# Interaction network on one core: the prologue's loads and first unit reordered, the diagonal term moved to the end of its sum, and zero matmuls ahead of the first real ones

### What is the reference?

```python
# x: (512, 64, 64) float32; W1, W2: (64, 4096); 64 features of 64 elements each
x0 = x[:, :, None, :]
h = x
xs = []
for W, b in ((W1, b1), (W2, b2)):
    z = (x0 * h[:, None, :, :]).reshape(b_, f0 * f0, d)
    h = relu(einsum('oc,bcd->bod', W, z) + b[None, :, None])
    xs.append(h)
pooled = sum(concatenate(xs, axis=1), axis=2)
return pooled @ Wfc.T + bfc
```

### What was edited?

The loads of group 0 are issued in the order in which unit 0 needs them, W1 is loaded and summed in two pieces, and unit 0 is made and multiplied chunk by chunk. The diagonal product now closes the sum of layer 1, in the prologue and in each step, and unit 0 opens it. The copies for the first three units of step 0 stand ahead of the first relu. All loads of group 1 and of W2 are issued before the diagonal loads of group 1. VectorE fills `h1` with zeros, and PE multiplies it four times before its first real matmul. In the diff `operand` copies are `fill`, and the waits for the loads of group 0's first four slots are split into one for each.

```diff
+WARM = 4
...
-            for slot in range(BLK + 1):
+
+            load_slot(0, 0, BLK)
+            load_slot(0, 0, 0)
+            sp.dma_start(w1s[:, 0:BLK, :], w1[:, 0:BLK, :]).then_inc(w1_loaded, DMA)
+            sp.dma_start(w1t_s[:, 0:BLK, :], w1t[:, 0:BLK, :]).then_inc(w1_loaded, DMA)
+            for slot in range(1, BLK):
                 load_slot(0, 0, slot)
-            sp.dma_start(w1s[:, :, :], w1).then_inc(w1_loaded, DMA)
-            sp.dma_start(w1t_s, w1t).then_inc(w1_loaded, DMA)
+            load_slot(0, 0, BLK + 1)
+            sp.dma_start(w1s[:, BLK:, :], w1[:, BLK:, :]).then_inc(w1_rest_loaded, DMA)
+            sp.dma_start(w1t_s[:, BLK:, :], w1t[:, BLK:, :]).then_inc(w1_rest_loaded, DMA)
+            for slot in range(BLK + 2, SLOTS):
+                load_slot(0, 0, slot)
             load_diag(0)
-            for slot in range(BLK + 1, SLOTS):
-                load_slot(0, 0, slot)
             sp.dma_start(bias_s[:, :], bias).then_inc(weights_loaded, DMA)
             sp.dma_start(wfc_s[:, :, :], wfc).then_inc(weights_loaded, DMA)
             sp.dma_start(bfc_s[:, :], bfc).then_inc(weights_loaded, DMA)
-            for slot in range(BLK + 1):
+            for slot in range(SLOTS):
                 load_slot(1, 1, slot)
+            sp.dma_start(w2s[:, :, :], w2).then_inc(w2_loaded, DMA)
             sp.wait_ge(zd_ready, 1)
             load_diag(1)
-            for slot in range(BLK + 1, SLOTS):
-                load_slot(1, 1, slot)
-            sp.dma_start(w2s[:, :, :], w2).then_inc(w2_loaded, DMA)
             load_h(0, 0, STORE_DMAS * DMA, None)
...
-            def layer1_end(g, s, parity, half):
-
-                act.wait_ge(z_used, number(s, ONE - 1) + 1)
-                if not (fixed(g) and g == 0):
+            def layer1_end(g, parity, half):
+
+                act.wait_ge(zd_used, g + 1)
+                if fixed(g) and g == 0:
+                    act.wait_ge(warm_used, 1)
+                else:
                     act.wait_ge(h1_stored, g * (STORE_DMAS * DMA))
...
-            layer1_end(0, -1, 0, 0)
...
+                        if fixed(s) and s == 0 and i == BLK - 2:
+                            layer1_end(0, 0, 0)
...
+            dve.memset(h1[:, :], 0.0).then_inc(warm_ready, 1)
+
             dve.wait_ge(w1_loaded, 2 * DMA)
-            dve.tensor_tensor(w1s[:, :, :], w1s[:, :, :], w1t_s, ALU.add).then_inc(w1_summed, 1)
-            dve.wait_ge(xa_loaded[0], BLK * SLOT_DMAS * DMA)
-            for i in range(ONE):
+            dve.tensor_tensor(w1s[:, 0:BLK, :], w1s[:, 0:BLK, :], w1t_s[:, 0:BLK, :], ALU.add
+                              ).then_inc(w1_summed, 1)
+            dve.wait_ge(operand_ready, 1)
+            many = chunks(0)
+            for a in range(many):
+                dve.wait_ge(x_first[a], SLOT_DMAS * DMA)
+                dve.tensor_tensor(z[:, 0, a, :], xs[:, 0, a, :], operand[0][:, :], ALU.mult
+                                  ).then_inc(zv_ready if a == many - 1 else zv_first, 1)
+            dve.wait_ge(w1_rest_loaded, 2 * DMA)
+            dve.tensor_tensor(w1s[:, BLK:, :], w1s[:, BLK:, :], w1t_s[:, BLK:, :], ALU.add
+                              ).then_inc(w1_summed, 1)
+            for i in range(1, ONE):
+                if i == RING - 1:
+                    dve.wait_ge(w1_summed, 2)
                 make(-1, i, 0)
...
-            diagonal(0)
-
-            pool.wait_ge(w1_summed, 1)
-            pool.wait_ge(xa_loaded[0], BLK * SLOT_DMAS * DMA)
             for b in range(BLK):
+                if b == 0:
+                    for a in range(chunks(0), BLK):
+                        pool.wait_ge(x_first[a], SLOT_DMAS * DMA)
+                if b == 1:
+                    for a in range(BLK):
+                        pool.wait_ge(x_first[a], SLOT_DMAS * DMA)
+                if b == RING - 1:
+
+                    pool.wait_ge(w1_summed, 2)
                 pool.wait_ge(xb_loaded[0][b], SLOT_DMAS * DMA)
                 make(-1, b, 0, BLK + b, 0)
+            diagonal(0)
 
             def step(s, parity, half):
-                if not is_last(s):
-                    diagonal(s + 1)
...
+                        if not is_last(s):
+                            diagonal(s + 1)
...
-                first, last = i == ONE, i in (ONE - 1, UNITS - 1)
-                pe.wait_ge(zv_ready, n + 1)
+                opens, closes = i in (0, ONE), i == UNITS - 1
+                very_first = fixed(n) and n == 0
+                if not very_first:
+                    pe.wait_ge(zv_ready, n + 1)
                 for a in range(BLK):
+                    if very_first and a < chunks(i) - 1:
+                        pe.wait_ge(zv_first, a + 1)
+                    elif very_first and a == chunks(i) - 1:
+                        pe.wait_ge(zv_ready, 1)
                     if a == chunks(i):
                         pe.wait_ge(zg_ready, n + 1)
                     mm = chunk(acc, weights[:, c * BLK + a], z[:, place, a, :],
-                               first and a == 0, last and a == BLK - 1)
+                               opens and a == 0, closes and a == BLK - 1)
                 mm.then_inc(z_used, 1)
 
             def diagonal(g):
                 pe.wait_ge(zd_ready, g + 1)
-                if not (fixed(g) and g == 0):
-                    pe.wait_ge(h1_ready, g)
-                chunk(acc1, w1s[0:DIAG, C1], zd[:, :], True, False).then_inc(zd_used, 1)
-
+                chunk(acc1, w1s[0:DIAG, C1], zd[:, :], False, True).then_inc(zd_used, 1)
+
+
+            pe.wait_ge(warm_ready, 1)
+            for n in range(WARM):
+                mm = pe.matmul(acc2[0:FEAT, :], h1[:, 0:FEAT], h1[:, :], start=True, stop=True)
+            mm.then_inc(warm_used, 1)
             pe.wait_ge(w1_summed, 1)
+            for i in range(ONE):
+                if i == 1:
+                    pe.wait_ge(w1_summed, 2)
+                use(-1, i)
             diagonal(0)
-            for i in range(ONE):
-                use(-1, i)
-            pe.wait_ge(w2_loaded, DMA)
 
             def step(s, parity, half):
-                if not is_last(s):
-                    diagonal(s + 1)
                 for i in range(first_unit(s), UNITS):
-                    if i == ONE and not (fixed(s) and s == 0):
-                        pe.wait_ge(h2_ready, s)
+                    if i == 0:
+
+                        pe.wait_ge(h1_ready, s + 1)
+                    if i == ONE:
+                        if not is_last(s):
+                            diagonal(s + 1)
+                        if fixed(s) and s == 0:
+                            pe.wait_ge(w2_loaded, DMA)
+                        else:
+                            pe.wait_ge(h2_ready, s)
                     use(s, i)
```

More of the change, by code:

```diff
@@ L133, in build @@
         w2_loaded = sem("w2_loaded")
+        w1_rest_loaded = sem("w1_rest_loaded")
+        x_first = [sem(f"x_first{a}") for a in range(BLK)]
         xa_loaded = [sem(f"xa_loaded{i}") for i in range(2)]
@@ L138, in build @@
         operand_ready = sem("operand_ready")
+        warm_ready = sem("warm_ready")
+        warm_used = sem("warm_used")
+        zv_first = sem("zv_first")
         zv_ready = sem("zv_ready")
@@ L205, in load_slot @@
             def load_slot(g, parity, slot):
-                loaded = xb_loaded[parity][slot - BLK] if slot >= BLK else xa_loaded[parity]
+                if slot >= BLK:
+                    loaded = xb_loaded[parity][slot - BLK]
+                else:
+                    loaded = x_first[slot] if fixed(g) and g == 0 else xa_loaded[parity]
                 sp.dma_start(xs[:, parity, slot, :], xp[g, slot]).then_inc(loaded, DMA)
@@ L332, in step @@
                         fill(s, i, BLK + i, 1 - parity)
+                        if fixed(s) and s == 0 and i == BLK - 2:
+                            layer1_end(0, 0, 0)
                         continue
-                    if i == ONE:
-                        act.wait_ge(xa_loaded[parity], (half + 1) * (BLK * SLOT_DMAS * DMA))
+                    if i == ONE and fixed(s) and s == 0:
+                        for a in range(BLK):
+                            act.wait_ge(x_first[a], SLOT_DMAS * DMA)
+                    elif i == ONE:
+                        act.wait_ge(xa_loaded[parity], (half + (1 if parity else 0))
+                                    * (BLK * SLOT_DMAS * DMA))
                     fill(s, i, i - ONE, parity)
@@ L339, in step @@
                     if i == ONE + BLK and not last:
-                        layer1_end(s + 1, s, 1 - parity, half + (1 if parity else 0))
+                        layer1_end(s + 1, 1 - parity, half + (1 if parity else 0))
             run(act, step)
@@ L382, in step @@
                     if i == 0:
-                        dve.wait_ge(xa_loaded[1 - parity],
-                                    (half + 1 + (1 if parity else 0)) * (BLK * SLOT_DMAS * DMA))
```

(22 more changed lines are left out.)

### Where does the old version spend its time?

How to read it: one execution, slowest core, us unless ns; L and a number is a source line. 1 busy time by engine, 2 the same in 40 slices (tenths; PEclk the granted TensorE clock), 3 DMA queues, 4 the chain that set the end, 5 groups by cost and what they waited for, 6 DMA issues and landing times.

```text
span 1390.2 us, 18950 instructions
## 1 busy us (share of the span) xinstructions
PE 1354.3 (97%) x6276; PEld 443.7 (32%) x6276; DVE 1161.8 (84%) x386; ACT 545.5 (39%) x1427; POOL 1183.9 (85%) x420
## 2 busy tenths in 40 slices
PE   4799999999999999999999999999999999999998
PEld 1233333333333333333333333333333333333332
DVE  3788988889888889877899888898888898888985
ACT  1434344334344344343343443443443443433422
POOL 5688988889888889888899888898888898888993
PEclk9899999999999999999999999999999999999999
DMA  9667556666666666566675566765666665666620
GB/s 337 167 170 189 180 163 176 175 176 199 172 167 176 161 196 193 172 158 172 164 200 178 161 175 159 199 192 173 180 169 163 195 188 162 165 178 167 191 72 1
DMA packets 58981, 240.95 MB, mean 173 GB/s; under 512 B 9686, under 2 KB 9686, under 8 KB 54742
## 3 DMA queue, kind: packets, MB, share of 16 engines
q1 hardware_dynamic: 51158, 228.69, 60.0%
q10 hardware_dynamic: 7808, 12.07, 2.6%
HBM read 228.66 MB, written 12.06 MB: 173 GB/s over the span
## 4 chain that ended last, share of the span: by engine, by line
PE 88%; DVE 4%; DMA 3%; issue 3%; ACT 1%; SPq 0%; ACTq 0%; POOL 0%; DVEq 0%; POOLq 0%
PE acc L445 88%; DVE z L370 4%; DMA hrep<-h_scratch 3%; SPq L219 0%; ACT h L315 0%; POOL zd L411 0%; ACT h L285 0%; ACTq L305 0%; SPq L208 0%; PE acc L487 0%; ACTq L303 0%; ACT operand L279 0%; DVE pooled L392 0%; ACT h L345 0%; ACT h L295 0%
## 5 line engine op out<-in xcount | busy, mean ns | idle before, releaser
L370 DVE TENSOR_TENSOR z<-hrep,operand 128x3072 f32<-128x3072 f32 (+1 forms) x256 | 771.4, 3082 | 166.8 <-DMA hrep<-h_scratch 149.4
L445 PE MATMUL acc<-z,w2s 128*64 128x512 f32 x4096 | 884.5, 592 | 3.8 <-ACT h L315 2.6
L403 POOL TENSOR_TENSOR z<-hrep,xs 128x1024 f32<-128x1024 f32 (+1 forms) x256 | 740.2, 2930 | 173.0 <-DMA hrep<-h_scratch 155.4
L279 ACT COPY operand<-xs 128x1024 f32<-128x1024 f32 x384 | 387.9, 1016 | 714.2 <-DVE z L370 452.3
L445 PEld LDWEIGHTS acc<-z,w2s 128*64 128x64 f32 x4096 | 288.6, 137 | 595.2 <-issue 574.4
L445 PE MATMUL acc<-z,w1s 128*64 128x512 f32 x2048 | 449.7, 597 | 7.8 <-DVE z L370 7.8
L370 DVE TENSOR_TENSOR z<-xs,operand 128x3072 f32<-128x3072 f32 (+1 forms) x128 | 390.6, 3084 | 35.9 <-ACT operand L279 27.0
L403 POOL TENSOR_TENSOR z<-xs 128x1024 f32<-128x1024 f32 (+1 forms) x128 | 370.2, 2927 | 0.0
L445 PEld LDWEIGHTS acc<-z,w1s 128*64 128x64 f32 x2048 | 145.8, 138 | 307.3 <-issue 286.9
L285 ACT ACTIVATE h<-h 128x64 f32<-128x64 f32 x256 | 61.7, 242 | 76.2 <-issue 76.2
L411 POOL TENSOR_TENSOR zd<-diag 96x1024 f32<-96x1024 f32 x32 | 76.2, 2380 | 16.9 <-DMA diag<-x 16.9
(11 more groups left out here) (6 smaller groups left out, 1.1 us busy)
## 6 DMA issues: line engine op xcount, KB each, us to landing
xs<-xp SPq DMA_DIRECT2D x256, 512.0 KB, 3.3
hrep<-h_scratch SPq DMA_DIRECT2D x32, 1680.0 KB
diag<-x SPq DMA_DIRECT2D x64, 256.0 KB, 12.7
diag<-x SPq DMA_DIRECT2D x64, 128.0 KB, 13.8
h_scratch<-h ACTq DMA_DIRECT2D x64, 128.0 KB
hrep<-h_scratch SPq DMA_DIRECT2D x32, 240.0 KB
hrep<-h_scratch SPq DMA_DIRECT2D x32, 128.0 KB
h_scratch<-h ACTq DMA_DIRECT2D x64, 56.0 KB
```

Of the source, the lines that this page charges most:

```text
L279: act.copy(operand[at(s, i)[1]][:, :], xs[:, x_parity, slot, :]).then_inc(operand_ready, 1)
L370: dve.tensor_tensor(z[:, place, 0:many, :], vectors(s, i, parity, 0, many), operand[buffer][:, :].unsqueeze(1).broadcast_to((P, many, W)), ...
L403: pool.tensor_tensor(z[:, place, lo:BLK, :], vectors(s, i, parity, lo, BLK), xs[:, x_parity, slot, :].unsqueeze(1).broadcast_to((P, BLK - ...
L445: mm = pe.matmul(acc[h * FEAT:(h + 1) * FEAT, :], weights[0:count], values[:, h * T:(h + 1) * T], start=first, stop=last)
```

### How long did it take before?

| what | value |
|---|---|
| median of three runs | 1391.35 us |
| the profiled execution's own time | 1392.05 us |
| its span | 1390.2 us |
| PE busy (matmul) | 1354.3 us, 97% |
| DVE busy | 1161.8 us, 84% |
| POOL busy | 1183.9 us, 85% |
| ACT busy | 545.5 us, 39% |
| mean granted clock | 0.996 of full speed |

### Faster or slower?

New time over old: 0.9966, so close to no change.

The changed kernel took 1387.8 us (median of nine runs), the kernel before beside it 1391.67 us. The ratio of the two is 0.9966, 95% interval 0.9954 to 0.9978: the medians are 3.9 us apart, the ratio stands for 4.7 us, and both are short of 0.5%. One of the nine runs of the changed kernel took 1610.61 us at a granted clock of 0.846, and the ratio leaves it out as a slow run. The profiled execution has a span of 1386.2 us, 4.0 us less than before.

The account below looks back on a forecast made before the run. PE was taken to bound the kernel once it runs, so only layer 2's start in group 0 counts. The sum was 1391.35 - 8.1 (earlier start) + 2.9 (lowered clock) = 1386.1 us, range 1381.5 to 1391.5 us.

Parts of the forecast that it names:

- That only the start of layer 2 counts: Loop after the prologue: PE bounds it, so it keeps its length; only when PE reaches group 0's layer 2 matters.
- Relu at 32.3 us: Prologue: the third copy can start near 31 us and the first relu near 32.3 us, instead of 37.12 us.
- by then layer 1 of group 0 is about done on PE: Prologue, at the first relu near 32.3 us: PE was taken to have about finished group 0's layer 1.
- 55.4 us forecast: Prologue: hrep at 52.1 us, then three VectorE chunks, so PE starts layer 2 at 55.4 us.
- From relu to hrep, 18.5 + 1.3 = 19.8 us: Prologue, first relu to landing of hrep: 18.5 us as before plus 1.3 us, so hrep lands at 52.1 us.
- the 1.3 us: Way from relu to hrep: 1.3 us added because W2 and the diagonal loads stand ahead in the queues.
- the 3.3 us forecast: Between hrep's landing and layer 2: VectorE makes three chunks at 1.1 us each.
- 2.9 us given back to the clock: After PE's wait of about 9 us for hrep: a lowered clock costs four units 2.9 us more.
- The zero matmuls gain nothing: Start of the prologue: they lie ahead of a stretch where PE waits for loads, so no gain.
- The rival, the diagonal exposed ahead of each relu: Each group's relu: half the diagonal's 1 us exposed in 31 steps, 1402 us; slower by over 0.5% had chance 0.05.
- the ring of four products: Loop: the ring of four was thought to hide the diagonal's 1 us between unit 3 and each group's relu.
- 8.1 us forecast for layer 2's start: End of the prologue: PE reaches layer 2 of group 0 at 55.4 us, 8.1 us earlier than before.

### Why was the prediction right, and where its steps missed?

**The time.** Forecast was a fall of 5.2 us, to 1386.1 us, with 1381.5 to 1391.5 us as the range. Measured was 1387.8 us against 1391.67 us (ratio 0.9966, interval 0.9954 to 0.9978), in the range and within 0.5%. Against a second measurement, with a ratio of 0.9961 (5.4 us), the forecast is closer still; part of that closeness is luck, as two errors below partly cancel.

**The main cause.** The gain lies in the prologue alone: PE reaches layer 2 of the first group at 57.23 us instead of 63.38 us, 6.15 us earlier, and gives back 2.2 us because its clock has fallen to half while it waits there. Two paths lead to that point, PE's own work on group 1 and the way of h from the first relu through DRAM (it comes back as `hrep`), and both parts of the change are needed for the whole gain. With the copies alone moved ahead of the first relu in the old kernel, PE reached layer 2 at 59.91 us and waited 6.08 us for hrep (1390.6 us, ratio 0.9992). With all but the copies, hrep was there at 52.48 us, but PE stood 9.88 us before group 1 and came to layer 2 at 61.08 us (1389.59 us, ratio 0.9986). The two gains at that point, 3.5 and 2.3 us, nearly add up to the 6.15 us.

**That only the start of layer 2 counts: right.** From there to the end it took 1326.8 us before, and 1326.3 and 1326.6 us in two variants of the changed kernel that came to layer 2 with the clock at full: one had its first relu put back ahead of the copies, the other eight extra matmuls in PE's gap. The moved diagonal costs nothing that can be seen in the loop.

**Relu at 32.3 us, "by then layer 1 of group 0 is about done on PE": the step that failed.** The forecast bound the relu by loads and copies; PE bound it. The relu started at 34.14 us. The third copy started at 30.29 us, even earlier than the 31 us forecast, but the relu then waited 2.84 us for PE. In two more executions with the same prologue it was the same: the third copy at 28.58 and 28.84 us, the relu after 3.43 and 3.62 us of waiting for PE, at 33.03 and 33.48 us. So the loads were forecast too late and PE too early, and the two errors partly cancel; that is luck. Two things had kept PE: VectorE's sum of the rest of W1, 832 columns, took 4.33 us while GpSimd multiplied (1.29 us for 1088 columns before, with GpSimd idle), and units 1 to 3 began at half clock after a wait of 6.55 us. With GpSimd held back during the sum it took 1.02 us, the relu started at 30.83 us and layer 2 at 54.60 us, against 55.4 us forecast. In the two further executions without that hold, layer 2 started at 55.51 and 55.83 us.

**From relu to hrep, 18.5 + 1.3 = 19.8 us: right.** It was 53.77 - 34.14 = 19.6 us, and 18.3 to 20.3 us in the variants. The reason given for the 1.3 us, loads that now stand ahead in the queues, fits the traces without being proven. From the issue of the load of `hrep` to its landing it took 13.8 us, against 13.7 us before; the time was added before that, where ScalarE's third store took 1.58 us to issue instead of 0.45 us, with the loads still at 221 GB/s from 34 to 36 us. With the relu put back ahead of the copies, it started almost as late, at 34.21 us, with the loads at 59 GB/s in that stretch, and the whole way took 18.3 us. VectorE's three chunks took 3.36 us, close to the 3.3 us forecast, so the error of 1.8 us in the relu went through to layer 2 as it was.

**2.9 us given back to the clock: right in kind, 0.7 us too much.** With eight matmuls in that gap the granted clock stayed at 1.00, and the stretch from layer 2 to the end fell from 1329.0 to 1326.6 us. Against the kernel before, the changed kernel gives back 2.2 us. The Trainium skill, "TensorE: Matmul & The Clock Gate", section "HAM oscillation — how this bites in real kernels", says that a burst behind a long wait for DMA starts with a throttled clock; the trace agrees (PEclk 0.50 from 52 to 62 us). The term was taken from four units of the old kernel after a like gap, which had 2.9 us. Its size isn't fixed by the length of the wait; it follows how long the clock stays at half once PE works again. That was 4.9 and 5.1 us in two executions of the changed kernel (1329.0 and 1329.1 us from layer 2 to the end), 3.4 us with only the copies moved in the old kernel (1328.1 us) and 2.7 us in the kernel without the zero matmuls (1327.6 us), after waits of 7.53, 6.93, 6.08 and 7.22 us.

**The zero matmuls gain nothing: right in the time.** Without them the kernel took 1387.48 us, with them 1388.26 us on the same chip. The clock that they raised was back at 0.50 from 18 to 24 us, and had fallen before unit 1 came at 20.92 us. The one profiled execution without them had its first relu 2.1 us later than the one beside it and layer 2 2.4 us later, and won 1.5 us of that back by a shorter stretch at half clock, so a small effect either way stays open.

**The rival, the diagonal exposed ahead of each relu (1402 us): didn't happen.** After the first one, the relus waited 55.3 us for PE in all, where they had waited 7.3 us, 1.5 us more for each of 31. None of it reached PE, whose layer 2 idled only 2.6 us outside the first wait. In the program PE itself needs such a relu only eight units later, about 27.7 us at 3.46 us for a unit; that the copies behind the relu come in time as well I put down to the ring of four products, which no run tested.

**What the sum missed.** 8.1 us forecast for layer 2's start and 6.15 us measured, because of the late relu; 2.9 us forecast for the clock and 2.2 us measured. Net 5.2 against 4.0 us in the span. In the second profiled execution it was 7.9 and 2.3 us, net 5.6 us, against the one profile of the kernel before, so a miss of 1.2 us is no more than what one kernel varies by.

### What carries over to other kernels?

An earlier first product is worth only what it brings to the next point at which an engine waits. Follow each of the parallel paths to that point (here PE's own work on the next group, and h through DRAM): shortening one shows the other. And look for the clock behind every wait that is left: an idle stretch of 6 to 7.5 us of PE cost about 1 to 2.5 us more than itself. When a step depends on when loads land, profile the same kernel more than once: its start of layer 2 moved by 1.7 us between executions.

### What did the hardware show that was not expected?

- VectorE's sum of two SBUF tensors ended 0.88 us after the end of a GpSimd product that had begun before it, and took 4.33 us instead of 1.02 us for the same 832 columns. GpSimd's next product, which ran beside the end of the sum, took 3.14 us where others of its size took 2.35 us, which looks like a delay in the other direction. VectorE's products beside GpSimd, which take one factor from PSUM, kept their pace (8.81 us for units 1 to 3 with GpSimd busy).
- The first matmuls of the kernel before ran at half pace (8 records in 2 us from 20 to 26 us, later 12) with a PEclk of 1.00 in the record. Until the first change of the clock the record doesn't show it; the pace does.
- In the changed kernel with GpSimd held, stores issued earlier, while the loads still ran (DMA share 1.04 from 32 to 34 us), took longer until the next load could start (7.0 us from relu to the issue of hrep's load, against 5.8 us).
